# A transformer block on one core: the batch loop as 35 straight iterations, with constant waits

## The diff under test

The loop and the register go, on all engines at once: every iteration is emitted as code of its own, with t a plain number.

```diff
         def schedule(eng, iteration):
 
-            for t in (-1, 0, 1):
-                iteration(t, t % 2)
-            with eng.Fori(2, NB - 3, 2) as t:
-                iteration(Batch(t), 0)
-                iteration(Batch(t, 1), 1)
-            for t in (NB - 2, NB - 1, NB, NB + 1):
+            for t in range(-1, NB + 2):
                 iteration(t, t % 2)
```

## What the kernel has to compute

```python
h = jnp.take(tok_weight, x, axis=0)                      # x: 32 x 512 ids, 256 channels
h = h + attn(layernorm(h), W_attn, W_proj)
h = h + ffn(layernorm(h), W1, b1, W2, b2)

def attn(x, W_attn, W_proj):
    q, k, v = split_heads(jnp.einsum('btc,fc->btf', x, W_attn))      # 16 heads of 16
    scores = jnp.einsum('bhqd,bhkd->bhqk', q, k) / math.sqrt(16)
    scores = scores + where(causal, slopes[:, None, None] * rel, -jnp.inf)
    y = jnp.einsum('bhqk,bhkd->bhqd', softmax(scores), v)
    return jnp.einsum('btc,oc->bto', merge_heads(y), W_proj)

def ffn(x, W1, b1, W2, b2):
    Wq1, Wq2 = quantize(W1), quantize(W2)                # clip(round(W / (mean|W| + eps)), -1, 1)
    h = relu(jnp.einsum('bsd,fd->bsf', x, Wq1) + b1)     # 1024 hidden
    return jnp.einsum('bsf,df->bsd', h, Wq2) + b2
```

## The kernel as it stood

| | |
|---|---|
| median of 3 runs | 2238.66 us (2236.14 to 2244.3) |
| profiled execution, its own time | 2251.64 us |
| its span in the profile | 2249.8 us |
| instructions in the span | 60468 |
| TensorE busy | 2024.7 us (90%) |
| VectorE busy | 1682.3 us (75%) |
| ScalarE busy | 1361.1 us (60%) |
| GpSimd busy | 1325.8 us (59%) |
| granted TensorE clock, mean | 0.974 |
| chain that ended last | PE 72%, DVE 8%, DMA 6%, issue 6%, ACTq 3% |

### Profiler output for the unedited kernel

How to read it: one execution, slowest core, us unless ns; L and a number is a source line. 1 busy time by engine, 2 the same in 40 slices (tenths; PEclk the granted TensorE clock), 3 DMA queues, 4 the chain that set the end, 5 groups by cost and what they waited for, 6 DMA issues and landing times.

```text
span 2249.8 us, 60468 instructions
## 1 busy us (share of the span) xinstructions
PE 2024.7 (90%) x16562; PEld 1431.9 (64%) x16562; DVE 1682.3 (75%) x5864; ACT 1361.1 (60%) x2625; POOL 1325.8 (59%) x2187
## 2 busy tenths in 40 slices
PE   3689999999999999999999999899999999999985
PEld 2346666667666666666666666666666666666654
DVE  5678787777777786877778777787777778777751
ACT  0356666656666565666656666565666666666663
POOL 2246675656676564666556666565566655566553
PEclk9899999999999999999999999999999999999998
DMA  3233333322333332333322333332233332233310
GB/s 94 82 85 102 87 101 104 92 78 74 94 94 106 100 83 60 93 95 106 99 80 77 93 90 97 104 93 68 83 93 95 106 94 82 68 92 94 97 41 27
DMA packets 196073, 197.22 MB, mean 88 GB/s; under 512 B 49818, under 2 KB 170778, under 8 KB 195610
## 3 DMA queue, kind: packets, MB, share of 16 engines
q1 hardware_dynamic: 177236, 174.24, 27.2%
q0 software_dynamic: 6144, 16.79, 3.0%
q10 hardware_dynamic: 12288, 1.60, 0.4%
HBM read 37.85 MB, written 17.83 MB: 25 GB/s over the span
## 4 chain that ended last, share of the span: by engine, by line
PE 72%; DVE 8%; DMA 6%; issue 6%; ACTq 3%; ACT 2%; POOL 1%; SPq 1%; DVEq 0%; POOLq 0%
PE pv_bank L867 12%; PE st_bank L826 11%; PE ffn_bank L935 11%; PE acc_bank L955 11%; PE s_bank L849 10%; PE front_bank L884 6%; PE front_bank L894 4%; DMA q_aug<-m_parts 3%; PE acc_bank L908 3%; ACTq L493 3%; PE front_bank L875 2%; DVE s_bank L583 1%; DMA inv_denom<-inv_scratch 1%; DVE stats L590 1%; PE ffn_bank L908 1%
## 5 line engine op out<-in xcount | busy, mean ns | idle before, releaser
L583 DVE CUSTOM_DVE_ANT_0 s_bank<-s_bank,mask 128x512 f32<-128x512 f32 (+3 forms) x2048 | 964.6, 510 | 263.3 <-PE s_bank L849 257.0
L505 ACT ACTIVATE prob<-st_bank 128x512 f32<-128x512 f32 x1280 | 736.7, 598 | 493.6 <-PE st_bank L826 334.8
L415 POOL TENSOR_SCALAR_AFFINE_SELECT prob<-prob 128x256 f32<-128x256 f32 (+1 forms) x1280 | 463.2, 371 | 616.3 <-ACT prob L505 607.5
L849 PE MATMUL s_bank<-k_aug,q_aug 102*128 102x512 bf16 (+3 forms) x2048 | 498.4, 305 | 72.4 <-DVE row_max L583 65.7
L826 PE MATMUL st_bank<-q_aug,k_aug 112*128 112x128 bf16 (+3 forms) x3584 | 511.1, 247 | 57.6 <-issue 24.1
L826 PEld LDWEIGHTS st_bank<-q_aug,k_aug 112*128 112x128 bf16 (+1 forms) x3584 | 242.4, 99 | 263.0 <-ACT prob L505 108.4
L428 POOL TENSOR_TENSOR h_lo<-h_full,h_hi 128x512 fp32r<-128x512 f32 x256 | 328.5, 1283 | 133.2 <-ACT h_hi L561 129.2
L867 PE MATMUL pv_bank<-prob,v_aug 128*32 128x512 f32 (+3 forms) x4096 | 358.8, 446 | 0.2 <-POOL prob L415 0.2
L935 PE MATMUL ffn_bank<-x2T_hi,w1T 128*128 128x256 f32 x1024 | 285.0, 311 | 24.1 <-ACT h_full L557 22.2
L583 DVE DVE_READ_ACCUMULATOR2_ANT row_max<- 128x1 f32 x2048 | 283.7, 139 | 0.7
L849 PEld LDWEIGHTS s_bank<-k_aug,q_aug 102*128 102x128 bf16 x2048 | 183.7, 99 | 134.7 <-DVE row_max L583 93.6
(11 more groups left out here) (111 smaller groups left out, 2918.0 us busy)
## 6 DMA issues: line engine op xcount, KB each, us to landing
q_aug<-parts SPq DMA_DIRECT2D x384, 128.0 KB, 2.5
k_aug<-parts SPq DMA_DIRECT2D x384, 128.0 KB, 2.5
res<-emb SPq DMA_DIRECT2D x32, 512.0 KB, 4.9
yT<-y_raw SPq DMA_DIRECT2D x128, 128.0 KB
inv_denom<-inv_scratch SPq DMA_DIRECT2D x64, 256.0 KB
out<-res SPq DMA_DIRECT2D x32, 512.0 KB, 2.9
q_aug<-m_parts ACTq DMA_DIRECT2D x384, 4.0 KB, 1.8
emb<-table,ids POOLq DMA_INDIRECT x128
```

Of the source, the lines that this page charges most:

```text
L415: pool.affine_select(out=v, in_=v, compare_op=ALU.is_ge, fill=0.0, base=0, pattern=pat, channel_multiplier=-1).then_inc(zero_done, 1)
L505: act.activation(prob[:, m, :], st_bank[n % 2][:], ACT.Exp).then_inc(exp_done, 1)
L583: ins = dve.tensor_tensor_reduce(bank_cols, bank_cols, mask[:, T - w:T], 1.0, MASKED, ALU.add, ALU.max, row_max[:, g % 2, GH * h + qb:GH * ...
L849: ins = pe.matmul(s_bank[n % 2][:, col:col + w], q_aug[0:K_SCORES, bp, GH * g + h, qb * P:qb * P + P], k_aug[0:K_SCORES, bp, GH * g + h, 0 ...
```

## Measured

Run time went down by 2.6%.

| | before | after |
|---|---|---|
| median of 4 runs | 2241.24 us (2236.14 to 2244.3) | 2182.66 us (2180.56 to 2186.91) |
| ratio | | 0.9743, 95% interval 0.9717 to 0.9769 |
| profiled execution, its own time | 2251.64 us | 2180.56 us |
| instructions in the span | 60468 | 49455 |
| iterations 2 to 29, mean in the trace | 66.83 us | 64.22 us |

What follows compares the result with a forecast made beforehand. TensorE was taken to bound the steady state. Replacing 28 loop iterations of 66.83 us by straight ones of 63.6 us saves 90 us, 80 us by iteration 2; 83 us taken gives 2156 us, 8 times in 10 between 2132 and 2192 us.

Steps and rivals of the forecast that it cites:

- TensorE bounds the steady state, and the change acts on iterations 2 to 29 only: Whole kernel: TensorE busy 90% of the span, holding 72% of the chain; only looped iterations 2 to 29 change.
- What goes away: Iterations 2 to 29, all five engines: register arithmetic, bare instructions around each wait and the branch go; transfers, buffers, matmul order stay.
- The branch: End of a loop round: the chain shows 1.74 us of issue in which nothing else was awaited.
- The sum, 28 x (66.83 - 63.6) = 90 us, cut to 83 us: Iterations 2 to 29: loop mean minus straight iteration gives 90 us; by iteration 2 it gives 80 us; 83 us taken.
- The straight iteration: A full straight iteration should take about 63.6 us, from iteration 30 (63.57 us) and iteration 1 from slot 10 (48.85 us).
- The deduction of 7 us: From 90 to 83 us: iteration 2 stands 0.4 us below the loop's mean, and 0.97 clock stretches come in straight code too.
- Code fetch as the way to a slower kernel: Straight code outruns its fetch, TensorE stands four times per iteration for 1.74 us: 105 us more, 2344 us; slower 0.03.
- The granted clock as part of the loop's mean: Iterations 2 to 29: stretches at granted clock 0.97 instead of 1.00 come in straight code too, so are not all the loop's.

## Review

### Why the prediction was right in sense and too large in size

**The main cause.** The gain is first of all the return of the loop: with 2 rounds in place of 14, register waits and all else kept, the kernel took 2218.84 us where the kernel before took 2248.95 us, 30 us for 12 returns. All 13 are then worth about 33 us. At each, TensorE, VectorE, ScalarE and GpSimd stood silent between their branch and the next instruction for 2.6 to 4.2 us, and TensorE's own pauses sum to 24.1 us. The second cause is the form of the waits: with constants throughout and no return, but with the waits in instructions of their own, the kernel took 2207.25 us, and with those waits folded into the working instructions 2183.95 us on the same chip, 23 us. On that chip the whole gain was 66 us (2250.43 to 2183.95), more than the 58.6 us of the timed result above. The two causes make 56 of the 66 us; the 10 us left are the register arithmetic or noise. By the medians the return is the larger of the two causes; the intervals (25 to 46 us for 13 returns, about 10 to 35 us for the waits) overlap.

**TensorE bounds the steady state, and the change acts on iterations 2 to 29 only.** Right. Its busy share rose from 90% to 92%, and the mean iteration fell from 66.83 to 64.22 us. VectorE came closer to it: its share of the chain rose from 8% to 15%, while TensorE's fell from 72% to 69%.

**What goes away.** The prediction named register arithmetic, the bare instructions around the waits, and the branch, without dividing the sum among them. Named right, but the arithmetic, first in its list, is the smallest part by the medians: about 75 instructions of 32 ns per iteration in TensorE's queue and as many of 35 to 40 ns on ScalarE and VectorE cost about 10 us in all, with nothing and some 20 us both within the intervals. Such instructions can stand in TensorE's queue while its earlier matmuls are still running: at the jumps back the queue was 2.0 us ahead of them. A wait in its own instruction is different: VectorE started 147 ns after the scores instead of 38 ns, and that delay lies between two engines. Part of it reaches the kernel's time: with VectorE's waits alone in that form the kernel took 2194.25 us against 2183.95 us, 10 us, where some 320 waits of 0.11 us add up to 35 us. The Trainium skill says in "Perfetto Trace Analysis", section "Sequencer Loop", that an engine instruction is pushed into a queue and waits there for its semaphore. This trace agrees as far as it goes: where the wait stood in the queued instruction itself, it started 109 ns earlier.

**The branch.** The prediction read 1.74 us of issue at the end of one round. The pause is only part of a return: a return was worth 2.5 us. In the trace of before the iteration behind a return is slow as well: the median of the 13 is 66.06 us, against 65.02 us for those of the same iterations that follow no return with two rounds. At the return around 1006 us VectorE and GpSimd came back 0.9 us later than TensorE.

**The sum, 28 x (66.83 - 63.6) = 90 us, cut to 83 us.** This is the step that was mis-sized, in both of its terms. The straight iteration was sized by iteration 1 from slot 10 on, and by iteration 30 at 63.57 us. Full straight iterations took 64.22 us on average: 17 of 28 between 63.5 and 64.2 us, but iterations 2 and 3, for instance, 65.58 and 65.37 us, each with one or two further pauses of TensorE of 0.8 to 1.3 us, behind the transfer q_aug<-m_parts or behind ScalarE (h_full). The excess lies behind slot 10, in the very part that was taken from iterations 1 and 30: it took 49.49 us on average, not 48.8. Why some iterations have these pauses was not tried. Two mild samples were taken for the mean, which cost 28 x 0.6 = 17 us. The loop's mean of 66.83 us came from a profiled execution of 2251.64 us, while the kernel's median was 2238.66 us, so it held up to 13 us that the timed runs do not have. Together that is up to 30 us, and 90 - 30 = 60 us, about what was measured. The deduction of 7 us for such things was too small.

**Code fetch as the way to a slower kernel.** The prediction feared that long straight code would run ahead of the fetch of code. It did not happen. The instruction queues moved fewer packets (133 and 121, against 156 and 249). Where code did arrive while engines stood is the loop: five or six packets in the 4.4 us behind each of its 13 jumps.

**The granted clock as part of the loop's mean.** The prediction doubted whether the stretches at 0.97 would go. They went: iterations 2 to 29 of before held 19 stretches of 3.4 us at the lower level of 1.2 GHz, those of after none, where the granted clock was 1.00 throughout. TensorE's busy time fell from 2024.7 to 2000.0 us for the same 16562 matmuls. Yet little of that is gain, as the rounds of before show by themselves. Its windows (us, busy time of each engine, granted clock, DMA share, GB/s) over iterations 4 and 5, then 14 and 15:

```profile
339.42:472.30 132.88, 125.51 (x1036) 89.72 (x1040) 103.48 (x364) 84.83 (x165) 82.58 (x136) 0.97 0.32 91
1009.01:1142.08 133.07, 122.79 (x1036) 87.22 (x1040) 103.20 (x364) 84.76 (x165) 82.50 (x136) 1.00 0.33 91
```

With two such stretches the round took 132.88 us and TensorE was busy 2.7 us longer; with none it took 133.07 us. In this pair the slower matmuls took the place of idle time (7.4 us against 10.3). Over all 14 rounds, the three without a stretch took 132.66 to 133.36 us, with a mean of 133.0; the eight with two took 132.88 to 136.51 us, with a mean of 134.2. So the clock is worth at most some 9 us of the 73 us between the two traces, an estimate from these means. With two rounds in place of 14 the trace has 7 such stretches, so a small part of a return's price may come by way of the clock.

**Left open.** How the 23 us of the separate waits divide among VectorE (10 us, measured), GpSimd, SyncE and ScalarE; the share of the arithmetic; and whether the silence at a return is the wait for code.

### What to carry to other kernels

When several engines run the same loop, price a return by every engine's silence between its branch and its next instruction (2.6 to 4.2 us here, for a price of 2.5 us), not by the busiest engine's pause alone (1.9 us on average); a longer body (14 iterations in a round instead of 2) takes most of that back while the waits still come from a register. Ask of each wait whether it stands in an instruction of its own: between two engines that hand work to each other in every slot, 0.1 us at each hand-over adds up, and here about a third of the sum reached the kernel's time on VectorE. What the register arithmetic costs was not separated from noise. And take a forecast's yardstick from several iterations and scale it to the median run, not to one profiled execution.

### What was not expected

A round of the loop could take the same time with stretches at half the clock (132.88 us) as without (133.07 us). Also, all 19 of those stretches came behind pauses of TensorE of 1.7 to 2.4 us, and about as many pauses of that length went by without one. In the changed kernel, where the longest pause of an iteration is 1.26 to 1.62 us, the clock stayed at its upper level of 2.4 GHz for all of iterations 2 to 29. A loop written with a single round was compiled to constant waits, so it showed the cost of the waits' form alone.
